# A vision tower with a routed expert layer: two row tiles loaded early, four token tiles added by one-hot products, expert passes in pairs

### What is the reference?

```
h = tokens(x)                                        # layernorm, x @ W, layernorm, position table
h = h + causal_attention(ln(h))                      # 16 heads of 16, quantized weights
h = h + tanh(ln(h) @ W @ A1 @ A2 + bias)
h = h + attention(ln(h))
# the expert layer: 16 experts, each takes its first 76 tokens in token order
score = softmax(xf @ Wg + bg); gate = max(score); idx = argmax(score)
pos = rank of the token among those of its expert; keep = pos < 76
y[e] = relu(buf[e] @ W1[e] + b1[e]) @ W2[e] + b2[e]   # 256 -> 1024 -> 256
h = h + where(keep, y[idx, pos] * gate, 0)
```

### Which lines change?

Token tiles 0 to 5 are scattered as before. Once their scatters are done and the last score product is through, SyncE loads the normalized half of the first two pair tiles ("xl"); the scatters of tiles 6 to 9 wait for these loads. For tiles 6 to 9 ScalarE makes a one-hot matrix of the slots 0 to 255 ("hot"), and TensorE adds the products of rows and one-hot matrix, and with the last tile the transpositions of the loaded rows, in PSUM; the copies of pair tiles 0 and 1 read that. The 29 products without use are gone. The passes go two by two: both first halves of the next two passes stand ahead of the second halves of the current two, and the rows of the next group are transposed between the two turns. The residual work of VectorE comes after both. GOAL, the scheduler's weights, has new values. The SyncE code that loads the experts' weights is unchanged.

```diff
+SENT = 6
@@ needs
-        step("pool", "scat", 0, t, ("act", "exp", 0, t), ("dve", "cnt", 0, t), ("sp", "z", 0, PIECES - 1))
+        step("pool", "scat", 0, t, ("act", "exp", 0, t), ("dve", "cnt", 0, t), ("sp", "xl", 0, 0) if t >= SENT else ("sp", "z", 0, PIECES - 1))
+        if t >= SENT:
+            step("act", "hot", 0, t, ("dve", "cnt", 0, t))
+            step("pe", "hot", 0, t, ("act", "hot", 0, t), *([("dve", "pv", 1, PAIRS - 1), ("act", "pt", 1, PAIRS - 1)] if t == SENT else []), *([("sp", "xl", 0, 0)] if t == TILES - 1 else []))
+    step("sp", "xl", 0, 0, ("pool", "scat", 0, SENT - 1), ("pe", "s", 1, PAIRS - 1))
@@ tower
+        def turned_in(m):
+
+            return Tp if m % 2 == 0 else [Hp[0][:, half, :] for half in range(2)] if m == PASSES - 1 else Yp
+
+        Xp = [Op, PTp]
@@ SyncE
+                if kind == "xl":
+                    sp.wait_ge(s_full, 2 * PAIRS)
+                    sp.wait_ge(scattered, 16 * SENT)
+                    for p in range(2):
+                        sp.dma_start(xe[:, pair_tile(p), DIM:2 * DIM], xbuf[128 * p:128 * p + 128, DIM:2 * DIM]).then_inc(xn_here, 16)
+                    continue
...
-            for t in range(0, XTILES, 2):
+            sp.wait_ge(pair_turned, 2)
+            for t in (4, 0, 2, 6, 8, 10):
@@ GpSimd, scat
+                    if n >= SENT:
+                        pool.wait_ge(xn_here, 32)
@@ TensorE
+                elif kind == "hot":
+
+                    if n == SENT:
+                        pe.wait_ge(on_ready, 2 * PAIRS)
+                        pe.wait_ge(pt_ready, 2 * PAIRS)
+                    pe.wait_ge(hot_ready, n - SENT + 1)
+                    r = rows(n)
+                    if n == TILES - 1:
+                        pe.wait_ge(xn_here, 32)
+                    for p in range(2):
+                        if n == TILES - 1:
+                            for kc in range(KC):
+                                mm(Xp[p][:, kc * 128:(kc + 1) * 128], xe[:, pair_tile(p), DIM + kc * 128:DIM + kc * 128 + 128], ident, is_transpose=True,
+                                   start=False, stop=False, skip_group_check=True)
+                        for kc in range(KC):
+                            ins = mm(Xp[p][:, kc * 128:(kc + 1) * 128], xnd[0:r, n, kc * 128:kc * 128 + 128], hot[0:r, n - SENT, p * 128:(p + 1) * 128],
+                                     start=n == SENT and kc == 0, stop=n == TILES - 1, skip_group_check=True)
+                        if n == TILES - 1:
+                            ins.then_inc(pair_turned, 1)
...
-            pe.wait_ge(p_ready, 2 * PAIRS)
-            for n in range(29):
-                mm(Sp[:, n % 2, 0:128], ones[:, :], ident[:, :], start=True, stop=True)
             for use in last_uses:
                 emptied(pe, use)
-            turn(Yp[0], pair_tile(0)).then_inc(pair_turned, 1)
             first_half(0)
-            turn(Yp[1], pair_tile(1)).then_inc(pair_turned, 1)
+            first_half(1)
             turn(Yp[0], late_tile(0)).then_inc(late_turned, 1)
...
+            for m in range(0, PASSES, 2):
+                turn_hidden(m)
+                if m < PASSES // 2:
+                    g = m // 2
+                    pe.wait_ge(hid_staged[0], m + 2)
+                    turn(Hp[1][:, 0, 0:256], pair_tile(2 * g + 2))
+                    turn(Hp[1][:, 0, 256:512], pair_tile(2 * g + 3)).then_inc(pair_turned, 1)
+                    pe.wait_ge(hid_staged[1], m + 2)
+                    turn(Hp[1][:, 1, 0:256], late_tile(g + 1)).then_inc(late_turned, 1)
+                turn_hidden(m + 1)
+                if m < PASSES - 2:
+                    first_half(m + 2)
+                    first_half(m + 3)
+                second_half(m)
+                second_half(m + 1)
@@ ScalarE
+                elif kind == "hot":
+                    r = rows(n)
+                    if n == SENT:
+                        act.wait_ge(l_slot, 16)
+                    act.wait_ge(slotf_ready, n - SENT + 1)
+                    link(eng.activation(hot[0:r, n - SENT, :], slotrow[0:r, :], ACT.Abs, scale=-1.0, bias=slotf[0:r, n:n + 1]))
+                    eng.activation(hot[0:r, n - SENT, :], hot[0:r, n - SENT, :], ACT.Relu, scale=-1.0, bias=1.0).then_inc(hot_ready, 1)
```

More of the change, by code:

```diff
@@ L109, in constants @@
     turn = (np.arange(SEQ - 1 + TROWS)[None, :] % SEQ == np.arange(SEQ)[:, None]).astype(np.float32)
-    return {"k_turn": turn, "k_tab": tab, "k_mask": mask.astype(mybir.dt.np(BF16)), "k_empty": empty.reshape(128, -1)}
+    return {"k_slot": np.arange(2 * 128, dtype=np.float32)[None, :], "k_turn": turn, "k_tab": tab, "k_mask": mask.astype(mybir.dt.np(BF16)), "k_empty": empty.reshape(128, -1)}
 def score_order(w):
@@ L211 @@
 PAIR, TILE, LAYER, EAGER = 6.86, 7.45, 114.2, 1000
-GOAL = {"exp": 51.8, "z": -33.6, "xs": 71.5, "tabs": -496.4, "cs": -850.2, "bs": -901.3, "asum": 179.0, "qs": -23.1, "fB": 377.8,
[4 rows of a table removed]
+GOAL = {"exp": 9.2, "z": -613.1, "xs": 38.8, "tabs": -857.6, "cs": -3181.7, "bs": -426.5, "asum": 309.3, "qs": -12.0, "fB": 80.0,
[4 rows of a table added]
 COST = {"pe": {"tb": 1.6, "cs": 0.5, "bs": 4.3, "qs": 0.3, "fB": 1.75, "fW": 1.75, "bo": 0.9, "tok": 2.6, "lnt": 0.23, "qk": 3.47, "v": 0.88, "s0": 0.68, "s1": 0.58,
-               "pt": 0.53, "pv": 0.56, "ot": 0.19, "proj": 0.88, "ffn": 0.88, "log": 0.54, "cnt": 0.16},
+               "pt": 0.53, "pv": 0.56, "ot": 0.19, "proj": 0.88, "ffn": 0.88, "log": 0.54, "cnt": 0.16, "hot": 0.9},
         "dve": {"cw": 2.9, "cs": 2.75, "bs": 0.45, "qs": 0.6, "qz": 1.38, "wo": 1.8, "bo": 0.36, "tok": 1.1, "tokn": 1.03, "lns": 0.58, "s": 1.55,
@@ L223 @@
         "pool": {"tabs": 6.0, "xs": 0.85, "tok": 1.13, "lns": 1.22, "km": 1.2, "lnx": 0.75, "scat": 1.9},
-        "act": {"xs": 2.14, "asum": 2.2, "lnx": 0.52, "fB": 0.5, "fW": 0.5, "lnt": 0.27, "qk0": 0.95, "qk1": 2.0, "v": 0.3, "s": 0.63, "pt": 0.46, "ot": 0.2, "ffn": 0.33, "log": 0.25, "exp": 0.65},
-        "sp": {"v": 6.78, "a1": 0.8, "z": 0.6, "w": 0.7, "b2": 3.4}}
+        "act": {"xs": 2.14, "asum": 2.2, "lnx": 0.52, "fB": 0.5, "fW": 0.5, "lnt": 0.27, "qk0": 0.95, "qk1": 2.0, "v": 0.3, "s": 0.63, "pt": 0.46, "ot": 0.2, "ffn": 0.33, "log": 0.25, "exp": 0.65, "hot": 0.85},
+        "sp": {"v": 6.78, "a1": 0.8, "z": 0.6, "w": 0.7, "b2": 3.4, "xl": 5.0}}
 MODE, SWITCH = {"s": 1, "pv": 2}, 0.09
@@ L348, in wanted @@
         return GOAL["wo"]
-    if kind in ("cs", "bs", "asum", "qs", "fB", "fW", "wo", "bo", "tabs"):
+    if kind in ("cs", "bs", "asum", "qs", "fB", "fW", "wo", "bo", "tabs", "xl"):
         return GOAL[kind]
@@ L371, in wanted @@
         return GOAL[kind] + PAIR * (TILE_IMGS * n // 2) + LAYER * l
-    if kind in ("proj", "ffn", "ffnr", "log", "exp", "cnt", "scat"):
-        return GOAL[kind] + PAIR * last_pair(n) + LAYER * (l or kind in ("log", "exp", "cnt", "scat"))
+    if kind in ("proj", "ffn", "ffnr", "log", "exp", "cnt", "scat", "hot"):
+        return GOAL[kind] + PAIR * last_pair(n) + LAYER * (l or kind in ("log", "exp", "cnt", "scat", "hot"))
     return GOAL[kind] + PAIR * n + LAYER * l
@@ L585, in tower @@
         idx = sb("idx", [128, XTILES], U32)
+        slotrow = sb("slotrow", [128, 2 * 128])
+        slotf = sb("slotf", [TROWS, TILES])
+        hot = sb("hot", [TROWS, TILES - SENT, 2 * 128])
         bank = [ctx.enter_context(nc.psum_tensor(f"bank{b}", [128, 1024], F32)) for b in range(4)]
@@ L618, in tower @@
             sem("bo_added"), sem("tanh_ready"), sem("top_ready"), sem("oh_ready"), sem("se_ready"))
+        l_slot, slotf_ready, hot_ready, xn_here = sem("l_slot"), sem("slotf_ready"), sem("hot_ready"), sem("xn_here")
         slots_ready, scattered, pad_zero, ohs_ready = sem("slots_ready"), sem("scattered"), sem("pad_zero"), sem("ohs_ready")
@@ L741, in _ @@
                     continue
+                if kind == "xl":
[4 more added lines that the diff above has]
+                    continue
                 if kind == "a1":
+                    sp.dma_start(slotrow[:, :], k["k_slot"][0, :].partition_broadcast(128)).then_inc(l_slot, 16)
                     sp.dma_start(attn1[:, :], i["in_attn1"]).then_inc(l_attn1, 16)
@@ L844, in _ @@
                 elif kind == "lnx" and l == 2:
+                    if n == 0:
+                        emptied(pool, uses[("bo", 0, 0)])
                     pool.wait_ge(xn_ready, xn_rank[n])
@@ L1067, in first_half @@
                     pe.wait_ge(pair_taken, m + 1 if m < 2 else m // 3 + 2)
+                if m in (3, 5, 7):
+                    pe.wait_ge(pair_taken, m // 2 + 2)
+                    pe.wait_ge(late_taken, m // 2 + 1)
                 for e in experts:
@@ L1079, in turn_hidden @@
             def turn_hidden(m):
+                if m == 1:
+                    pe.wait_ge(pair_taken, 2)
+                    pe.wait_ge(late_taken, 1)
+                elif m % 2 and m < PASSES - 1:
+                    pe.wait_ge(y_summed, m - 1)
                 for half in range(2):
```

(60 more changed lines are left out.)

### What does the profiler show before the change?

One profiled execution on the slowest core, in us unless ns is written; L12 is line 12 of the kernel. 1 busy time (PEld: TensorE's weight loads), 2 busy tenths in 40 slices (PEclk: granted clock), 3 DMA queues, 4 the chain that ended last, 5 costly groups with the idle time before them and its releaser, 6 DMA issues.

```text
span 338.2 us, 8858 instructions
## 1 busy us (share of the span) xinstructions
PE 318.2 (94%) x3244; PEld 230.8 (68%) x3244; DVE 195.9 (58%) x532; ACT 171.4 (51%) x485; POOL 132.1 (39%) x245
## 2 busy tenths in 40 slices
PE   4997999999999999999999999788999999999993
PEld 3785778788897888888888788584464464464461
DVE  4356999748358967765956999821252351351350
ACT  0949945575546676666665576611450450450440
POOL 2147787724325874556644553640003012012012
PEclk9899999999999999999999999969999999999999
DMA  6999900000000051430013417939999998974300
GB/s 226 409 391 415 428 35 20 23 21 23 17 25 13 21 164 53 166 117 24 18 40 83 176 52 261 378 108 363 385 391 389 349 397 323 347 288 151 108 10 13
DMA packets 38234, 61.05 MB, mean 181 GB/s; under 512 B 10591, under 2 KB 29000, under 8 KB 37840
## 3 DMA queue, kind: packets, MB, share of 16 engines
q1 hardware_dynamic: 33912, 51.14, 43.0%
q10 hardware_dynamic: 2632, 7.10, 5.5%
q0 software_dynamic: 1648, 2.24, 2.0%
HBM read 54.21 MB, written 8.48 MB: 185 GB/s over the span
## 4 chain that ended last, share of the span: by engine, by line
PE 76%; DVE 10%; issue 4%; POOL 4%; DMA 3%; ACT 1%; DVEq 0%; POOLq 0%
PE bank L1108 13%; PE bank L1075 13%; PE bank L961 9%; PE bank L1014 5%; PE bank L991 5%; PE bank L1001 4%; PE bank L972 4%; PE bank L1086 4%; PE bank L1030 3%; PE bank L1037 3%; PE bank L946 3%; PE bank L937 2%; PE bank L1020 2%; DVE st L1308 2%; PE bank L895 2%
## 5 line engine op out<-in xcount | busy, mean ns | idle before, releaser
L862 POOL DMA_INDIRECT out<-mid,idx x12 | 11.7, 976 | 97.6 <-DVE mid L1497 97.6
L843 POOL TENSOR_TENSOR mid<-mid,tab 128x608 f32<-128x608 f32 x32 | 38.3, 1203 | 28.1 <-PE bank L991 21.1
L1108 PE MATMUL bank<-early,mid 128*64 128x256 f32 (+1 forms) x448 | 43.7, 381 | 0.0
L1271 ACT ACTIVATE mid<-bank,cols 128x64 f32<-128x64 f32 (+1 forms) x128 | 25.8, 331 | 25.1 <-PE bank L1086 25.1
L1075 PE MATMUL bank<-early,mid 128*64 128x512 f32 (+1 forms) x192 | 36.2, 596 | 0.7 <-ACT mid L1254 0.7
L1108 PEld LDWEIGHTS bank<-early,mid 128*64 128x64 f32 (+1 forms) x448 | 25.3, 123 | 15.8 <-issue 2.9
L1401 DVE TENSOR_REDUCE mx<-bank 102x16 f32<-102x608 f32 x32 | 25.2, 787 | 18.3 <-PE bank L991 18.1
L961 PE MATMUL bank<-xnT,attn 128*128 128x256 f32 (+1 forms) x160 | 34.8, 371 | 0.7 <-DVE attn L1349 0.7
L961 PEld LDWEIGHTS bank<-xnT,attn 128*128 128x128 f32 x160 | 29.0, 190 | 4.3 <-issue 1.3
L828 POOL TENSOR_TENSOR rs<-rs,mhalf 128x1 f32<-128x1 f32 (+2 forms) x50 | 29.5, 591 | 4.2
L937 PE MATMUL bank<-early 128*128 128x256 f32 (+2 forms) x120 | 28.1, 395 | 0.0
(11 more groups left out here) (161 smaller groups left out, 630.0 us busy)
## 6 DMA issues: line engine op xcount, KB each, us to landing
early<-in_w SPq DMA_DIRECT2D x52, 512.0 KB, 7.8
expert_in<-k_empty SPq DMA_DIRECT2D x6, 514.0 KB, 26.2
early<-in_xf SPq DMA_DIRECT2D x4, 768.0 KB, 16.8
early<-in_xt ACTq DMA_DIRECT2D x4, 768.0 KB, 22.6
xnT<-in_w SPq DMA_DIRECT2D x4, 512.0 KB, 7.9
tokens<-in_w SPq DMA_DIRECT2D x4, 512.0 KB, 8.6
attn<-in_w SPq DMA_DIRECT2D x4, 512.0 KB, 8.6
mid<-expert_in SPq DMA_DIRECT2D x6, 257.0 KB, 6.1
```

The lines of the kernel that those rows point to most:

```text
L843: eng.tensor_tensor(km[:, n % 2], bc(kT[:, :, n * PCOLS:(n + 1) * PCOLS], 2, 4), bc(bc(quarterm[:, :], 2, PCOLS), 1, KC), ALU.mult).then_i ...
L1108: ins = mm(Yp[m % 2][a * width:(a + 1) * width, 0:DIM], hT[:, m % 2, c, a * width:(a + 1) * width], w2s[e % W2_SLOTS][:, c, :], start=c == ...
L1271: ins = eng.activation(hT[:, m % 2, c, a * width:(a + 1) * width], Tp[0][:, c * 128 + a * width:c * 128 + (a + 1) * width], ACT.Relu, bias ...
```

### What were the times without the change?

| | |
|---|---|
| median of 3 runs | 340.2 us (338.78 to 340.99) |
| profiled execution, its own time | 340.15 us, span 338.2 us |
| PE (TensorE) busy | 318.2 us, 94% |
| DVE, ACT, POOL busy | 195.9, 171.4, 132.1 us |
| moved by DMA | 61.05 MB |
| chain that ended last, by engine | PE 76%, DVE 10%, issue 4%, POOL 4%, DMA 3% |

### What was predicted before the run?

TensorE was taken as the limit from the first expert product on; hand-over gains against waits for weights put its end near 341.5 us, 9 later, less some 1.5 for the new plan: 347.5 us predicted, 8 in 10 between 338 and 353.

### Did it help?

Slower: a run takes 9.2% more time than it did.

The changed kernel takes 371.2 us (median of 4 runs, 368.93 to 374.06) against 340.26 us before: 1.0916 times the time, 95% interval 1.0852 to 1.098, about 31 us slower. The forecast, 347.5 us and at most 353, had the side right and the size far too small.

The account below looks back on a forecast made before the run.

Parts of the forecast that it names:

- TensorE end near 341.5 us: End of the expert passes: last result 9 us later than before, after 87 us of work from 245 on plus waits for weights.
- 17 us and 1 of latency: Loads ahead of w1 of experts 10 and 11: 6.3 MB released by second half 2 take 17 us plus 1 latency.
- 8 us lost ahead of product 7: Wait for w1 of experts 10 and 11: TensorE has only 10 us of other work meanwhile, so 8 lost.
- at 245: Start of experts 4 and 5: 6.3 MB from 227.16 us at 372 GB/s gives 244, with latency 245.
- Only one or two us for the last pair: Last w2 pair, 2.1 MB released by second half 8: costs 1 to 2 us.
- a low clock at the hand-over: Hand-over without filler products: low clock may cost 2 us, hidden by the wait for weights of experts 4 and 5.
- 1.5 us given back for the new plan: Attention part under the new plan, which the forecaster couldn't read: some 1.5 us taken off the predicted loss.
- The hand-over's 6.5 us: Before the first expert product: one-hot route starts it 5.5 us earlier, near 226; fewer transpositions and a short wait add 1.

### Why the prediction had the side right and the size wrong

**The main cause of the 31 us is the order of the expert passes against the unchanged gates of the weight loads**, the events that SyncE waits for before it issues a load. With the passes put back in threes and all else of the change kept, the kernel took 344.29 us instead of 371.2. The new order alone on the kernel before took 364.75 instead of 340.17. With TensorE's new order kept and only the loads asked for in the order of need, 348.69; about 18.8 of these 22.5 us are the loads, the rest stood in the trace before they began. Two first halves now run ahead of the two second halves that release W2 slots, and in SyncE's program the W1 loads of experts 10 and 11 stand behind the W2 loads of 6 to 9, which wait for that release. The prediction named this mechanism, and these places of it: product 3 (the first half of experts 4 and 5, counted from 0), product 7 (experts 10 and 11) and the last pair of second halves. What failed were terms of its sum, the start of product 3 and the clock above all. It had TensorE end near 341.5 us; the last result came at 363.77. Of these 22 us, 8.0 are the start of product 3, 7.3 the clock, and 3.0, 3.1 and 2.6 the waits ahead of product 7, of product 10 and of the last pair, less 1.8 where the work took less than counted.

- **"17 us and 1 of latency" for 6.3 MB (8 us lost ahead of product 7).** It took 20.4 us from the first issue at 278.66 to the landing at 299.07, and TensorE waited 11.0. The same 6.3 MB took 20.6 us from 312.67 to 333.28, the last 2.1 MB 9.3 us from 344.26 to 353.55. Taken together these give 374 GB/s and 3.7 us on top, where the forecast had 372 GB/s and 1 us, for which it named no row. Loads that are issued later and share the engines don't explain the 3.7 us: behind the second and third of these groups none was issued, and in the last full microsecond ahead of the landing the DMA engines were only 0.16 and 0.32 busy. Only ahead of product 7 were others under way, those of experts 12 and 13, issued from 289.35 on; what they took there isn't known. The Trainium skill, DMA: Bandwidth & Descriptors, section Anatomy of one DMA, fits one transfer of GpSimd's path with a fixed part of about 2.0 us plus the time of its bytes. The nearest row of that path here, the last scatter in the kernel before, took 2.81 us for 76 rows; SyncE's groups of loads show more than that fixed part.
- **Product 3 "at 245".** It started at 253.04. Of the 8 us, 5.8 are the last scatter, down at 232.94 instead of 227.16, and 2.3 the short latency: from the end of the last scatter to product 3 it takes 20.1 us here, and 20.2 with the new order alone, where the forecast had 17.8. Of the scatter's 5.8 us, 4.0 are its landing: the early row load stands in SyncE's program ahead of six prefetches and held them until 214.98 us, instead of 204.03 for the first of them before the change, and the scatter then took 6.79 us to land, while another queue moved 1.26 MB. With the prefetches put first it took 2.90, as before the change (2.81), and the other queue moved 0.01 MB meanwhile. The other 1.8 are a later issue, which follows the slots of the last tile. The Trainium skill says on the page DMA: Bandwidth & Descriptors, section Issuing engines are not separate DMA queues, that transfers of all issuing engines run on the same 16 DMA engines and interleave. This trace agrees: GpSimd's scatter took 6.79 us beside SyncE's late prefetches and the stores behind them, and 2.90 where the prefetches had gone ahead.
- **Only one or two us for the last pair, none ahead of product 10.** Measured: 4.1 and 3.1. Most of both is the same latency term, 2.7 us short each time; the wait ahead of product 10 wasn't foreseen at all.
- **The clock.** The forecast counted a low clock at the hand-over and held it to be hidden, and gave nothing for it after the waits. At the hand-over nothing was lost in the passes: the granted clock was 0.50 until 226 us and back at 1.00 from 227 on, and the first two first halves took 7.09 us at the full clock. Behind three of the four waits it was 0.50 (1.2 GHz), and these three stretches of products took 21.7 us for 14.4 us of work: 7.3 us that no term held.
- **1.5 us given back for the new plan.** In the changed kernel's trace the last tile's slots came at 225.03 us instead of 223.41, the other way. That isn't the plan's doing as far as the traces show: in the five kernels with the new plan, nearly the same program up to there, the slots came at 221.98, 222.51, 223.42, 223.93 and 225.03 us, 223.4 in the mean, and in two with the old plan at 223.17 and 223.41. So no run shows the 1.5 us, nor a loss.
- **The hand-over's 6.5 us.** The first product was forecast near 226; it started at 228.37, as the slots came 1.6 us later and the way from them to the product took 3.3 us instead of 2.4. With passes in threes and prefetches first it started at 225.79, before the change at 231.52. So the one-hot route does start the products sooner. Yet that kernel took 341.5 us against 339.33 for the one before: the early start was given back in waits of 2.1 us for a row tile and 3.1 us for the last bias, and 1.8 us of half clock behind the second, as these loads still begin after the last scatter. The forecast saw this for the weights but had no term for the row tiles and the last bias.

The sum of the changed kernel from the trace: weights 26.0, half clock 7.3, row tiles 2.9, earlier first product -3.2, a transposition and a wait less between the first two products -0.9, 32.1 in all; the last product's result came 31.3 us later (363.77 against 332.50).

### What carries over to other kernels?

When an order of work changes, write down for every load which event releases it and which event needs it, in the new order, and put the loads of one queue in the order of need: here a few lines on SyncE were worth about 19 of the 31 us and TensorE's code needed no change. SyncE issues in the order of its program, so its first waiting entry holds all behind it: a small early load put ahead of prefetches moved the first of them from 204.03 to 214.98 us, into the traffic of the last scatter. A head start of the compute engine is worth only what the loads behind it can follow: ask what starts them, and whether that moved too. And before a difference between two traces is put down to an edit, look whether it was there ahead of the edited code: here up to 4.5 us were.

### What did the runs show of the hardware that was not expected?

A wait can cost more than its length. After waits of 7.9 and 11.0 us TensorE took 5.49 and 6.25 us for a first half that takes 3.6, and its granted clock was 0.50 just before. A loss of 1.7 to 1.8 us also stood behind waits of only 3.0 and 3.1 us in the two kernels with passes in threes, and behind one of 3.1 us with the new order alone (8.92 us for two first halves), but not behind the 3.1 us ahead of product 10 in the changed kernel (7.22 us). Behind these short waits the clock fell only when TensorE was at work again. In the kernel with passes in threes, whose wait ends at 256.24 us, the stretches show it as the third figure from the end:

```profile
255.00:256.00 1.00, 0.00 (x0) 0.00 (x0) 0.93 (x4) 0.00 (x0) 0.00 (x0) 1.00 1.02 406
256.00:257.00 1.00, 0.76 (x16) 0.50 (x20) 0.97 (x3) 0.00 (x0) 0.00 (x0) 1.00 1.03 410
257.00:258.00 1.00, 1.00 (x16) 0.48 (x12) 0.64 (x2) 0.00 (x0) 0.89 (x1) 0.51 1.04 414
```

So a granted clock of 1.00 at the end of a wait doesn't say that the wait was free.

The scatter of the last 76 rows took 2.8 to 3.7 us to land in the four kernels where the prefetches of weights had gone ahead, and 5.4 to 6.8 us in the three where they were issued late.

The same code did not start its last stage at the same time. The slots of the last tile came up to 3.1 us apart in the profiled executions of kernels that are nearly the same up to there (221.98 to 225.03 us). Whether that belongs to the kernel or to the execution isn't known.
